# Causal attention: the diagonal mask written into the PSUM bank by ScalarE ahead of the logits product

**Profile.** How to read it: one execution, slowest core, us unless ns; L and a number is a source line. 1 busy time by engine, 2 the same in 40 slices (tenths; PEclk the granted TensorE clock), 3 DMA queues, 4 the chain that set the end, 5 groups by cost and what they waited for, 6 DMA issues and landing times. The chain is left out here.

```text
span 3352.0 us, 55978 instructions
## 1 busy us (share of the span) xinstructions
PE 3258.8 (97%) x20528; PEld 2368.1 (71%) x20528; DVE 2118.9 (63%) x4396; ACT 1380.8 (41%) x2650; POOL 2111.9 (63%) x772
## 2 busy tenths in 40 slices
PE   6999999999997999999999999999999999979999
PEld 6999999999997555555555555555555555548887
DVE  5566664322224888888888888888888888821111
ACT  2111111000000466666666666666666666650000
POOL 3455553211111689999999999999999999940000
PEclk9999999999998899999999999999999999989999
DMA  7777874444445231330432244033223303035664
GB/s 246 258 235 231 247 232 152 157 149 143 146 144 119 48 59 39 71 70 19 72 70 43 42 71 70 16 75 70 42 43 71 71 15 76 20 120 186 195 199 164
DMA packets 328611, 376.78 MB, mean 112 GB/s; under 512 B 64608, under 2 KB 243168, under 8 KB 326368
## 3 DMA queue, kind: packets, MB, share of 16 engines
q1 hardware_dynamic: 327984, 374.00, 40.7%
q10 hardware_dynamic: 432, 0.26, 0.0%
HBM read 226.27 MB, written 146.83 MB: 111 GB/s over the span
## 5 line engine op out<-in xcount | busy, mean ns | idle before, releaser
L1058 POOL TENSOR_TENSOR p_probs<-p_probs 128x2048 f32<-128x2048 f32 (+3 forms) x474 | 1755.9, 3712 | 158.8 <-PE p_o L1174 101.5
L1087 ACT ACTIVATE p_probs<-p_shared 128x512 f32<-128x512 f32 (+1 forms) x2240 | 1161.0, 591 | 546.1 <-PE p_shared L1157 352.3
L1228 DVE TENSOR_REDUCE p_mx<-p_shared 128x1 f32<-128x512 f32 x1536 | 965.1, 681 | 73.6 <-PE p_shared L1134 72.0
L1134 PE MATMUL p_shared<-p_k_st,p_q_st 96*128 96x512 f32 x1536 | 607.5, 416 | 2.3 <-DMA p_v_st<-v_rows 1.6
L1157 PE MATMUL p_shared<-p_q_st,p_k_st 98*128 98x512 f32 x1536 | 559.0, 408 | 1.0 <-DMA p_q_st<-p_m_lo 0.8
L1174 PE MATMUL p_o<-p_probs,p_v_st 128*32 128x512 f32 (+3 forms) x5120 | 551.3, 536 | 0.0
L1134 PEld LDWEIGHTS p_shared<-p_k_st,p_q_st 96*128 96x128 f32 x1536 | 290.8, 191 | 198.7 <-ACT p_probs L1087 49.5
L372 PE MATMUL p_qk<-p_xt_hi,p_w_hi 128*128 128x256 f32 x1280 | 359.7, 281 | 39.8 <-DVE p_xt_lo L451 37.3
L1157 PEld LDWEIGHTS p_shared<-p_q_st,p_k_st 98*128 98x128 f32 x1536 | 286.8, 190 | 136.2 <-ACT p_probs L1087 42.5
L1232 DVE CUSTOM_DVE_ANT_0 p_shared<-p_shared,p_hidden 128x384 f32<-128x384 f32 (+1 forms) x512 | 309.7, 646 | 79.0 <-PE p_shared L1140 76.7
L373 PE MATMUL p_qk<-p_xt_lo,p_w_hi 128*128 128x256 f32 x1280 | 359.2, 281 | 0.0
(11 more groups left out here) (102 smaller groups left out, 4273.7 us busy)
## 6 DMA issues: line engine op xcount, KB each, us to landing
p_q_st<-q_halves SPq DMA_DIRECT2D x384, 128.0 KB, 4.7
p_x<-in_L_attn_hidden_states SPq DMA_DIRECT2D x64, 512.0 KB, 3.9
p_xt<-in_x_cols SPq DMA_DIRECT2D x16, 1024.0 KB, 8.1
xt_halves<-p_xt_hi SPq DMA_DIRECT2D x32, 512.0 KB, 5.0
xt_halves<-p_xt_lo SPq DMA_DIRECT2D x32, 512.0 KB, 6.0
q_halves<-p_f_hi SPq DMA_DIRECT2D x64, 256.0 KB, 3.0
q_halves<-p_f_lo SPq DMA_DIRECT2D x64, 256.0 KB, 2.6
p_xt_hi<-xt_halves SPq DMA_DIRECT2D x32, 512.0 KB, 3.6
```

Of the source, the lines that this page charges most:

```text
L1058: pool.tensor_tensor(total, total, probs[:, place(g, t), :, q0:BANK], ALU.add).then_inc(add_ok, 1)
L1087: act.activation(out, src, ACT.Exp, scale=SM_SCALE).then_inc(p_ok, 1)
L1134: mm = pe.matmul(to, queries(h0), k_st[u][0:MROW, x * BANK:(x + 1) * BANK], start=True, stop=True)
L1228: ins = dve.tensor_reduce(mx[:, i % PER, h, x:x + 1], bank("max", g, n), AX.X, ALU.max)
```

**Timings so far.**

| what | before |
|---|---|
| time, median of 3 (lowest to highest) | 3352.17 us (3350.36 to 3353.7) |
| the profiled execution: time, span of its trace | 3353.76 us, 3352.0 us |
| TensorE busy, share of the span | 3258.8 us, 97% |
| VectorE busy | 2118.9 us, 63% |
| ScalarE busy | 1380.8 us, 41% |
| GpSimd busy | 2111.9 us, 63% |
| GpSimd's additions of exponentials (474 of them, all forms) | 1755.9 us |
| exponentials on ScalarE (the page's largest group, 2240) | 1161.0 us |
| attention in the page's 40 slices | about slices 14 to 36 |

**Computes.**

```python
q = _apply_rope((xn @ Wq.T).reshape(2, 2048, 32, 32).transpose(0, 2, 1, 3), cos, sin)
k = _apply_rope((xn @ Wk.T).reshape(2, 2048, 8, 32).transpose(0, 2, 1, 3), cos, sin)
v = (xn @ Wv.T).reshape(2, 2048, 8, 32).transpose(0, 2, 1, 3)
k, v = jnp.repeat(k, 4, axis=1), jnp.repeat(v, 4, axis=1)
logits = jnp.einsum('bhqd,bhkd->bhqk', q, k) * 32 ** -0.5
logits = jnp.where(jnp.tril(jnp.ones((2048, 2048), bool)), logits, finfo.min)
out = jnp.einsum('bhqk,bhkd->bhqd', softmax(logits), v)
x = x + out.transpose(0, 2, 1, 3).reshape(2, 2048, 1024) @ Wo.T + ffn(xn)
```

**Change tried.** On a diagonal bank that the plan has seeded, ScalarE copies the mask (a new tile, `below`) into the bank first, and TensorE's product of keys and queries accumulates onto it (`start=False`); the product with the identity is left out. The plan looks for the bank when the logits use two places earlier is issued (`SEED_AHEAD`), among banks whose last use wrote all of their 512 columns; if it finds none, the bank is masked as before. The plan also has four other constants (`LEAD`, `RESERVE`, `HUNGER`), and simulates the seeds.

```diff
--- before.py
+++ after.py
@@ -526,6 +526,7 @@
 STARTS = [min(b for b in range(NB) if BANKS[b][0] == t) for t in range(NS)]
 BANKS_SHARED = 7
 SHARE = {"max": 5, "logits": 4}
+SEED_AHEAD = 2
 NP = 12
 CHAIN = 6
 
@@ -652,14 +653,14 @@
 
 
 
-    LOAD, ENTER, LEAVE, AFTER, DRAIN, WAKE, SEEN, LEAD = 105, 92, 145, 105, 148, 50, 50, 0.471
+    LOAD, ENTER, LEAVE, AFTER, DRAIN, WAKE, SEEN, LEAD = 105, 92, 145, 105, 148, 50, 50, 0.5
     LATENCY = {"sp": {"maxima": 2000, "load": 5000}}
     TIMES = {"high": (173, 267), "take": (494, 597), "upper": (476, 597), "lower": (597, 678), "columns": (635, 717),
              "invert": (190, 253), "rows": (645, 727), "norm": (605, 690)}
     ENOUGH = 4
     FIRST = {"max": -1000, "logits": 0}
-    RESERVE = {"max": 800, "logits": 1000}
-    HUNGER = {"max": 1250, "logits": 250}
+    RESERVE = {"max": 0, "logits": 1200}
+    HUNGER = {"max": 1000, "logits": 1200}
 
     def __init__(self):
         self.orders = {"pe": [], "act": [], "dve": [], "pool": [], "sp": []}
@@ -670,6 +671,7 @@
         self.values = False
         self.at = {"max": 0, "logits": 0, "value": 0}
         self.bank_left = [None] * BANKS_SHARED
+        self.bank_full = [False] * BANKS_SHARED
         self.bank_of, self.freed_by = {}, {}
         self.ends = {"max": GROUPS * N_USES, "logits": GROUPS * NB, "value": N_EVENTS}
         for c in range(CH):
@@ -730,11 +732,21 @@
 
         return min(range(BANKS_SHARED), key=lambda at: (self.bank_time(at), at))
 
-    def give_bank(self, use, left):
-
-        at = self.first_bank()
+    def give_bank(self, use, left, full, at=None):
+
+        at = self.first_bank() if at is None else at
         self.bank_of[use], self.freed_by[use] = at, self.bank_left[at]
-        self.bank_left[at] = left
+        self.bank_left[at], self.bank_full[at] = left, full
+
+    def seed_next(self, k):
+
+        g, b = divmod(k, NB)
+        if g >= GROUPS or BANKS[b][1][0] != "diagonal":
+            return
+        whole = [at for at in range(BANKS_SHARED) if self.bank_full[at] and self.bank_left[at][0] != "lower"]
+        if whole:
+            self.give_bank(("logits", g, b), ("exp", g, b), True, min(whole, key=lambda at: (self.bank_time(at), at)))
+            self.post("act", ("seed", g, b), self.TIMES["take"], [self.freed_by["logits", g, b]])
 
     def opens_sums(self, ahead=0):
 
@@ -746,6 +758,8 @@
 
         time = self.ready(self.needs(kind, ahead))
         if time is None or (kind == "value" and not self.opens_sums(ahead)):
+            return time
+        if kind == "logits" and ("logits", *divmod(self.at[kind], NB)) in self.bank_of:
             return time
         bank = self.bank_time(self.first_bank())
         return None if bank == float("inf") else max(time, bank)
@@ -764,7 +778,8 @@
             k = self.at[kind]
             g, b = divmod(k, NB)
             t, (_, c, j, _, _) = BANKS[b]
-            return ([("exp", *divmod(k - SHARE["logits"], NB))] if k >= SHARE["logits"] else []) + (
+            seeded = [("seed", g, b)] if ("logits", g, b) in self.bank_of else []
+            return seeded + ([("exp", *divmod(k - SHARE["logits"], NB))] if k >= SHARE["logits"] else []) + (
                 [("maxima", g, c)] if j == 0 else [])
         g, e = self.event(ahead)
         sums = sums_of(g)
@@ -836,7 +851,7 @@
             use = ORDER[n]
             if use[0] == "turn":
                 end, c = self.run(kind, [60]), use[1]
-                self.give_bank(("max", g, n), ("bank", g, n))
+                self.give_bank(("max", g, n), ("bank", g, n), False)
                 self.finish(("turned", g, c), end)
                 self.post("act", ("high", g, n), self.TIMES["high"], [("turned", g, c)])
                 self.post("dve", ("bank", g, n), (200, 270), [("high", g, n)])
@@ -846,7 +861,7 @@
                 wide = BANK if use[0] == "whole" else (i % PER + 1) * P
                 heads = 1 if use[0] == "whole" else x
                 end = self.run(kind, [full(wide)] * heads + ([max(62, 0.453 * x * P)] if use[0] == "part" and x > 1 else []))
-                self.give_bank(("max", g, n), ("bank", g, n))
+                self.give_bank(("max", g, n), ("bank", g, n), heads * wide == BANK)
                 self.finish(("found", g, n), end)
                 held = 85 + heads * wide + 175 * (use[0] == "part" and x == 1)
                 self.post("dve", ("bank", g, n), (held + 68 * (n in LARGEST_AFTER), held + 82), [("found", g, n)])
@@ -855,8 +870,11 @@
             g, b = divmod(self.at[kind], NB)
             t, (what, c, j, _, per) = BANKS[b]
             cols = per * (BANK - q_from(t) - P) if what == "rest" else BANK
-            end = self.run(kind, [full(cols)] * (1 + (what == "diagonal")))
-            self.give_bank(("logits", g, b), ("exp", g, b))
+            seeded = ("logits", g, b) in self.bank_of
+            end = self.run(kind, [full(cols)] * (1 + (what == "diagonal" and not seeded)))
+            if not seeded:
+                self.give_bank(("logits", g, b), ("exp", g, b), cols == BANK)
+            self.seed_next(self.at[kind] + SEED_AHEAD)
             self.finish(("logits", g, b), end)
             slot = divmod(NS * g + t - NP, NS)
             needs = [("logits", g, b)] + ([("exp", *divmod(NB * g + b - 1, NB))] if g + b else [])
@@ -877,7 +895,7 @@
             c, n = STEPS[t][0], CH * g + STEPS[t][0]
             end = self.run(kind, [1.667 * (BANK - q_from(t))], True)
             if self.opens_sums():
-                self.give_bank(("sums", g, c), ("lower", g, c))
+                self.give_bank(("sums", g, c), ("lower", g, c), True)
             self.finish(("value", g, e), end)
             if what == "weigh" and t in LAST:
                 needs = [("value", g, e)] + ([("norm", *divmod(n - 2, CH))] if n > 1 else [])
@@ -915,6 +933,7 @@
         masks = s.sb("masks", [P, 2, GQ, P], F32R)
         ones = s.sb("ones", [P, HD], F32)
         hidden = s.sb("hidden", [P, BANK], F32)
+        below = s.sb("below", [P, GQ, P], F32)
 
         q_st = [s.sb(f"q_st{u}", [P, CH, GQ, BANK], F32R) for u in range(2)]
         k_st = [s.sb(f"k_st{u}", [P, SEQ], F32R) for u in range(2)]
@@ -943,6 +962,7 @@
         stage_ok = s.sem("stage_ok")
         m_hi_ok = s.sem("m_hi_ok")
         m_in = [s.sem("m_in0"), s.sem("m_in1")]
+        seed_ok = s.sem("seed_ok")
         st_ok = s.sem("st_ok")
         p_ok = s.sem("p_ok")
         v_ok = s.sem("v_ok")
@@ -959,24 +979,25 @@
         model = Plan()
         plan = model.orders
         assert in_order(plan["dve"])
+        seeds = [x[1:] for x in plan["act"] if x[0] == "seed"]
 
         def bank(*use):
 
             return shared[:, model.bank_of[use], :]
 
-        def wait_for_bank(pe, *use):
+        def wait_for_bank(eng, *use):
 
             if model.freed_by[use] is None:
                 return
             kind, g, n = model.freed_by[use]
             if kind == "exp":
-                pe.wait_ge(p_ok, NB * g + n + 1)
+                eng.wait_ge(p_ok, NB * g + n + 1)
             elif kind == "lower":
-                pe.wait_ge(ol_ok, CH * g + n + 1)
+                eng.wait_ge(ol_ok, CH * g + n + 1)
             elif ORDER[n][0] == "turn":
-                pe.wait_ge(turn_used, CH * g + count("turn", n + 1))
+                eng.wait_ge(turn_used, CH * g + count("turn", n + 1))
             else:
-                pe.wait_ge(piece_used, N_PIECES * g + count("piece", n + 1))
+                eng.wait_ge(piece_used, N_PIECES * g + count("piece", n + 1))
 
         block = ctx.enter_context(nc.Block())
 
@@ -1069,6 +1090,14 @@
                 act.wait_ge(sm_ok, N_USES * g + n + 1)
                 act.activation(m_hi[:, c % 2, :], bank("max", g, n)[0:GQ * PER, 0:P], ACT.Copy).then_inc(m_hi_ok, 1)
 
+            act.wait_ge(cast_ok, 4)
+
+            def seed(g, b):
+
+                wait_for_bank(act, "logits", g, b)
+                act.activation(bank("logits", g, b).rearrange("p (h q) -> p h q", h=GQ), below[:], ACT.Copy
+                               ).then_inc(seed_ok, 1)
+
             def exponential(g, b):
                 t, (kind, c, j, h, per) = BANKS[b]
                 q0 = q_from(t)
@@ -1104,6 +1133,8 @@
                     upper(g, n)
                 elif kind == "exp":
                     exponential(g, n)
+                elif kind == "seed":
+                    seed(g, n)
                 elif kind == "high":
                     take_high(g, n)
                 else:
@@ -1113,7 +1144,7 @@
         def _(pe):
             pe.wait_ge(consts_in, 32)
             pe.wait_ge(set_ok, 5)
-            pe.wait_ge(cast_ok, 3)
+            pe.wait_ge(cast_ok, 4)
 
             def use_bank(g, n):
 
@@ -1151,7 +1182,11 @@
                 to, q0 = bank("logits", g, b), q_from(t)
                 if j == 0 and b == STARTS[t]:
                     pe.wait_ge(m_in[c % 2], 32 * (CH // 2 * g + c // 2 + 1))
-                wait_for_bank(pe, "logits", g, b)
```

(16 more changed lines are left out.)

**Forecast.** TensorE was taken to set the attention stage's time: 256 x 0.234 us = 60 us leave it, giving 3292 us; 12 us taken back for GpSimd and banks gives 3304 us, range 3284 to 3345 us.

**Effect.** About level: a run takes 0.28% less time than it did.

The kernel after takes 3344.39 us (median of 10 runs, 3339.64 to 3347.68) against 3352.43 us for the kernel before in the same runs. The ratio is 0.9972 with a 95% interval of 0.9964 to 0.998: 8.0 us less, where 48 were forecast.

What follows compares the result with a forecast made beforehand.

Steps and rivals of the forecast that it cites:

- a stream without slack: Attention stage, 1250 to 2800 us: TensorE is busy for all 1550 us, so what leaves its stream should leave the span.
- the term for waits on GpSimd and on banks: Attention stage: late GpSimd additions and seeded banks being occupied longer take back an estimated 12 us of the gain.
- The price of the product: Diagonal banks in attention: 256 second products at 0.234 us each, 60 us leaving TensorE if all are seeded.
- GpSimd as the limit: Attention stage: GpSimd's additions do not shrink; 94.5% busy becomes about 97.6%, delaying TensorE's row sums or freeing of probability slots.
- ScalarE's writes and the early claim on a bank: Diagonal banks: 256 ScalarE writes at 597 ns add 153 us, which fit; seeded banks leave six or fewer for the rest.
- The fear that TensorE's waits for them: Slower case at 256 diagonals: 0.35 us stopped at each, 90 us against 60 us, giving 3382 us; chance of slower 0.12.
- The switches: TensorE's order in attention: the plan's new thresholds move switches between value products and the others, with either sign; no size given.

**Why the prediction was right in direction and wrong in size.**

**The main cause.** With the mask product simply left out of the kernel before, in the same order, with the same banks and nothing added, the kernel took 3333.4 us against 3353.1 us: a removed 60 us of TensorE's stream was worth 19.7 us. The other 40 us came back as waits, 33 us of them at score products that are the first into a PSUM bank, 5 us at switches between scores and value products: 662 of the score products started over 30 ns late in place of 314. From 1250 to 2800 us the weight loads for the shared banks waited 156 us for VectorE's maxima in place of 93 us, and as long as before for ScalarE's exponentials (88 and 87 us); not all of such a wait delays a product. When VectorE's reductions of those banks read half of their columns as well, the same TensorE program took 3297.1 us. Halved reductions alone, with the product kept, took 3330.4 us. So they gave 22 us with the product in place and 36 us without it, and the product was worth 33 us beside them in place of 20 us. The new plan's order of work took a further 7.7 us (3341.1 us, with neither the product nor ScalarE's writes of the mask), and ScalarE's writes some 3 us (3344.4 us, the intervals of the two overlap). That is 60 - 40 - 8 - 3 = 9 us, and 8.0 us were measured.

**The step that failed.** The prediction read TensorE's busy time, 1550 of 1550 us in two long windows, as a stream without slack, so that what leaves it leaves the span. The records overlap, though. A product of 512 columns is recorded with 0.40 us while products follow each other every 0.234 us, so a product can start 0.1 us late without an idle gap. The Trainium skill says on its page "TensorE: Matmul & The Clock Gate", in the section "Step-by-step: what each phase is for", that the drain of one product overlaps the fill of the next, so that a stream is spaced more closely than a single product lasts. The trace agrees, with 0.40 us rows 0.23 to 0.24 us apart. Start times would have shown lost time in the kernel before already: 314 products that open a bank were late (38 us), and 123 us were lost at switches between scores and value products. In the prediction's sum, the term for waits on GpSimd and on banks was 12 us; with nothing written by ScalarE and no bank claimed early, 40 us came back. That the measured 3344.4 us still lies in the stated range, 0.6 us below its upper end, is due to the width of the range and not to its working.

**The price of the product** was right as far as it went: 256 x 0.234 us = 60 us, and all 256 banks were seeded. It is the time that TensorE no longer streams columns, and not what the stage gains.

**GpSimd as the limit.** The prediction named GpSimd, 94.5% busy, first of the two things, with the seeded banks, for which it took 12 us back. With its additions cut to half, on top of the product left out, the kernel took 3331.0 us instead of 3333.4 us: at this pace GpSimd holds up next to nothing. It does bind further on. With the product left out and VectorE's reductions halved, the row sums' weight loads waited 26.5 us for it from 1250 to 2800 us, against 7.4 us with whole reductions, and 17 us more were lost between value products.

**ScalarE's writes and the early claim on a bank.** The prediction gave ScalarE room for 153 us more, and its busy time had that room: 256 writes at 602 ns, for some 3 us of time. The fear that TensorE's waits for them, 0.35 us at each of 256 banks, would make the kernel slower did not come true: the weight loads waited for a write 49 times, 16.7 us in all, and without the writes, in the same order, the kernel took 3341.1 us against 3344.4 us, with overlapping intervals. Waits for ScalarE's exponentials did grow, from 87 us in the kernel before to 145 us in the kernel after (1250 to 2800 us), but they are 129 us without the writes too, so most of that belongs to the new order.

**The switches** were left with "either sign". The new plan has 424 pairs of switches between scores and value products instead of 375. The time lost at them went from 122.6 to 145.6 us by the start times. With the product kept on TensorE and no writes by ScalarE, the new order cost 18.8 us (3371.8 us against 3353.1 us), and 18.1 us of lost time were added at the switches.

The Trainium skill says on its page "Perfetto Trace Analysis", in the section "Optimization Strategy", that the same gap repeating on the engine that should be saturated can mean that there is too little SBUF or PSUM for the next tile. In this case's trace the waits for banks are late starts and not gaps in TensorE's busy time: 576 score products over 30 ns late after against 314 before, and 662 with the product alone left out. Whether more banks would shorten them no run here shows.

What stays open: whether ScalarE's writes in the old order would have kept more of the 19.7 us, what the plan's five changed constants (`LEAD`, two each in `RESERVE` and `HUNGER`) do by themselves, and what shorter exponentials would give in the new order. None of these was tried.

**What to carry to other kernels.**

An engine that shows as fully busy is not shown to be the limit when its records overlap: compare the distance between starts with the shortest such distance for the same shape before pricing what leaves its stream. Where TensorE fills a small ring of PSUM banks, work taken from it is worth only what the readers of the banks can follow (here 19.7 of 60 us); leaving the work out, with nothing else changed, tells that in one run. And measure a new order of work with the old work in it: here it cost 19 us.

**What the runs showed of the hardware.**

- A bank freed late delayed two products. In the kernel after, at 1501 us, a max product whose weight load had waited for VectorE came 0.31 us after its predecessor, where 0.23 us is usual. That weight load and the product stand at the same start (1501.01). The next weight load began 0.10 us later and took 0.19 us, and the next product came 0.28 us on, where 0.17 us follow a product of 384 columns when nothing waits. The same happened again at 1501.60.
- VectorE's reduction of half a PSUM bank (256 of 512 columns) took 419 ns against 679 to 681 ns for a whole one, 62% of the time for half of the columns.
- GpSimd's engine could be relieved of half its work in the stage (716 to 375 us of a 750 us window, with the mask product left out) with a change of 2 us in the time.
